# Chunk decays from the edge rows of the decay tiles, by one transpose in place of four two-column products

### Which function is being tuned?

```python
def step(carry, xs):
    hk, hv = carry
    qt, kt, vt, st, Gt = xs
    dec = jnp.exp(Gt)
    s_in = st * jnp.exp(-Gt)
    A = jnp.einsum('ebhik,ebhjk->ebhij', qt, kt) * SCALE * tril
    ok = dec * (jnp.einsum('ebhij,ebhjm->ebhim', A, s_in) + SCALE * jnp.einsum('ebhik,ebhkm->ebhim', qt, hk))
    qv = jax.nn.softmax(ok, axis=-1)
    qvg = qv * dec
    Tm = jnp.einsum('ebhim,ebhjm->ebhij', qvg, s_in) * tril
    ov = jnp.einsum('ebhij,ebhjd->ebhid', Tm, vt) + jnp.einsum('ebhim,ebhmd->ebhid', qvg, hv)
    gl = jnp.exp(Gt[..., -1, :])
    s_rem = st * jnp.exp(Gt[..., -1:, :] - Gt)
    hk = hk * gl[..., None, :] + jnp.einsum('ebhck,ebhcm->ebhkm', kt, s_rem)
    hv = hv * gl[..., :, None] + jnp.einsum('ebhcm,ebhcd->ebhmd', s_rem, vt)
    return ((hk, hv), ov)
```

### Which lines change?

The four products of `LS` with the two columns `halves` are gone, and with them the exponential that made `EF` of their sums. Instead the half-tile decays are taken from rows that exist: the last row of exp(G) is the decay of the second half, and exp(-G) x `EG` in row 0 is the decay of the first. VectorE multiplies the first 32 rows of `EN` and `EG` into partitions 0 to 63 of a new tile `EDGE`, ScalarE writes exp of the last 32 rows of G into partitions 64 to 127, TensorE transposes `EDGE` after the `OV` products, and ScalarE copies the wanted columns to `EF`. In ScalarE's order the copy of V (`KV`) now stands ahead of `SP_`; in GpSimd's order `FAC` stands behind `SLA`.

```diff
@@ gpsimd, chunk
                 if on:
-                    wait(g, S["ef"], m + 2)
-                    wait(g, S["sp"], m - 1)
-                    g.tensor_tensor(FAC[:, w, :], EF[:, 1 - w, :, 1], EF[:, w, :, 0], ALU.mult).then_inc(S["fac"], 1)
                     wait(g, S["sin"], m + 1)
                     wait(g, S["last"], m + 1)
                     wait(g, S["h_ps"], m - 1)
                     hold(g, S["turn"])
                     g.tensor_scalar(SLA[:, w], SIN[:, w], META[:, w, 3:4], 1.0, ALU.mult, ALU.mult)\
                         .then_inc(S["sla"], 1)
+                    wait(g, S["ef"], m + 2)
+                    wait(g, S["sp"], m - 1)
+                    g.tensor_tensor(FAC[:, w, :], EF[:, 1 - w, :, 1], EF[:, w, :, 0], ALU.mult).then_inc(S["fac"], 1)
@@ tensor, chunk
                 if on:
                     wait(pe, S["ls"], m + 1)
-                    mm(ps[:, 0, 0:D], cumT[:, :], LS[:, w, 0:D], start=True, stop=True)
-                    for pr in range(2):
-                        last = mm(ps[:, 0, D + 2 * pr:D + 2 * pr + 2], LS[:, w, pr * P:(pr + 1) * P], halves[:, :],
-                                  start=True, stop=True)
-                    last.then_inc(S["g_ps"], 1)
+                    mm(ps[:, 0, 0:D], cumT[:, :], LS[:, w, 0:D], start=True, stop=True).then_inc(S["g_ps"], 1)
                 m, w, on = at(2)
...
                     last.then_inc(S["ov_ps"], 1)
+                m, w, on = at(0)
+                if on:
+                    wait(pe, S["edge0"], m + 1)
+                    wait(pe, S["edge1"], m + 1)
+                    tr(ps[:, 4, 0:P], EDGE[:, :]).then_inc(S["g_ps"], 1)
@@ scalar, chunk
                     A(EG[:, :], LS[:, w, 0:D], ACT.Exp, scale=GN).then_inc(S["eg"], 1)
-                    wait(act, S["g_ps"], m + 1)
+                    wait(act, S["g_ps"], 2 * m + 1)
                     A(EN[:, :], ps[:, 0, 0:D], ACT.Exp, scale=-1.0).then_inc(S["en"], 1)
-                    wait(act, S["fac"], m)
-                    A(EF[:, w], ps[:, 0, D:D + 4].rearrange("p (a b) -> p a b", a=2), ACT.Exp).then_inc(S["ef"], 1)
+                    for pr in range(2):
+                        last = A(EDGE[64 + 32 * pr:96 + 32 * pr, :], ps[96:128, 0, pr * P:(pr + 1) * P], ACT.Exp)
+                    last.then_inc(S["edge1"], 1)
                     wait(act, S["qvg"], m - 1)
                     A(DEC[:, w], ps[:, 0, 0:D], ACT.Exp).then_inc(S["dec"], 1)
...
                     A(EO[:, :], SBO[:, :], ACT.Exp).then_inc(S["eo"], 1)
                 m, w, on = at(1)
                 if on:
+                    edge = ps[:, 4, 0:P].rearrange("p (a n) -> p a n", n=32)
+                    wait(act, S["fac"], m)
+                    wait(act, S["g_ps"], 2 * m + 2)
+                    A(EF[:, w, :, 0], edge[:, 0:2, 0], ACT.Copy)
+                    A(EF[:, w, :, 1], edge[:, 2:4, 31], ACT.Copy).then_inc(S["ef"], 1)
                     wait(act, S["st"], 2 * m)
                     wait(act, S["ov_ps"], m - 1)
+                    wait(act, S["v_ps"], m + 1)
+                    A(KV[:, w, 1, :, :], ps[:, 7, 0:D].rearrange("p (h d) -> p h d", h=HEADS), ACT.Copy)\
+                        .then_inc(S["vv"], 1)
                     wait(act, S["fac"], m + 1)
                     for pr in range(2):
                         last = A(SP_[:, w, pr], ST[:, pr], ACT.Copy, scale=FAC[:, w, pr:pr + 1])
                     last.then_inc(S["sp"], 1)
-                    wait(act, S["v_ps"], m + 1)
-                    A(KV[:, w, 1, :, :], ps[:, 7, 0:D].rearrange("p (h d) -> p h d", h=HEADS), ACT.Copy)\
-                        .then_inc(S["vv"], 1)
@@ vector, chunk
                     V.tensor_reduce(MXO[:, :], heads(OKD[:, :]), AX, ALU.max).then_inc(S["mxo"], 1)
+                m, w, on = at(1)
+                if on:
+                    wait(dve, S["en"], m + 1)
+                    wait(dve, S["g_ps"], 2 * m)
+                    for pr in range(2):
+                        last = V.tensor_tensor(EDGE[32 * pr:32 * pr + 32, :], EN[0:32, pr * P:(pr + 1) * P],
+                                               EG[0:32, pr * P:(pr + 1) * P], ALU.mult)
+                    last.then_inc(S["edge0"], 1)
+                m, w, on = at(2)
+                if on:
                     wait(dve, S["eo"], m)
                     wait(dve, S["mxo"], m + 1)
                     V.tensor_tensor(heads(SBO[:, :]), heads(OKD[:, :]), bc(MXO[:, :], HD),
                                     ALU.subtract).then_inc(S["sbo"], 1)
```

More of the change, by code:

```diff
@@ L95, in xattn_gsa_moe @@
         cumT = sb("cumT", [P, P])
-        halves = sb("halves", [P, 2])
         ones = sb("ones", [P, P])
@@ L194, in xattn_gsa_moe @@
         FAC = sb("FAC", [P, 2, 2])
+        EDGE = sb("EDGE", [P, P])
         AM = sb("AM", [P, 2, HEADS, P])
@@ L225, in xattn_gsa_moe @@
             "d_out0", "d_out1", "d_out2", "d_out3")
-        sem("iota", "cmem", "csel", "halves", "foldq", "foldw", "foldg", "m_ps", "m1", "m2")
+        sem("iota", "cmem", "csel", "edge0", "edge1", "foldq", "foldw", "foldg", "m_ps", "m1", "m2")
         sem("m1c", "vo_cb", "attn_ps", "bn1", "bn2", "cbcn", "ce", "comb", "d21", "kq", "kq_ps", "lg", "lsq", "macc",
@@ L667, in _ @@
             pe.wait_ge(S["tables"], 2)
-            pe.wait_ge(S["csel"], 4)
+            pe.wait_ge(S["csel"], 5)
             pe.wait_ge(S["foldw"], NG)
             pe.wait_ge(S["states0"], 3)
-            pe.wait_ge(S["halves"], 5)
             nexte = [pe.alloc_register("next0"), pe.alloc_register("next1")]
@@ L1037, in _ @@
             V = nc.vector
[L1038 to L1041, removed]
             dve.wait_ge(S["csel"], 4)
-            V.tensor_scalar(cumT[0:64, :], cumT[0:64, :], GN, None, ALU.subtract).then_inc(S["halves"], 1)
+            V.tensor_scalar(cumT[0:64, :], cumT[0:64, :], GN, None, ALU.subtract).then_inc(S["csel"], 1)
             dve.wait_ge(S["d_w1"], 16 * 2)
@@ L1383, in chunk @@
                 if on:
-                    wait(dve, S["g_ps"], m - 1)
+                    wait(dve, S["g_ps"], 2 * m - 2)
                     wait(dve, S["eg"], m - 1)
```

### What did one profiled run look like?

How to read it: one execution, slowest core, us unless ns; L and a number is a source line. 1 busy time by engine, 2 the same in 40 slices (tenths; PEclk the granted TensorE clock), 3 DMA queues, 4 the chain that set the end, 5 groups by cost and what they waited for, 6 DMA issues and landing times.

```text
span 1645.6 us, 44651 instructions
## 1 busy us (share of the span) xinstructions
PE 1579.6 (96%) x11915; PEld 1313.9 (80%) x11916; DVE 1202.9 (73%) x3341; ACT 1044.1 (63%) x2621; POOL 1037.9 (63%) x2341
## 2 busy tenths in 40 slices
PE   7999973999999999999999999999999999999889
PEld 6888852888888888888888888888888887888777
DVE  5999963777777777777777777777777777777623
ACT  3888871666666666666666666666666666666455
POOL 2477774566666666666666666666666666666533
PEclk9999985999999999999999999999999999999989
DMA  8677644122222222222222222222222222222166
GB/s 296 210 259 246 222 174 168 37 40 47 38 45 42 38 46 41 38 48 38 38 48 38 40 47 38 45 42 38 46 40 38 48 38 38 48 38 40 29 195 216
DMA packets 72410, 134.31 MB, mean 82 GB/s; under 512 B 9264, under 2 KB 30384, under 8 KB 71344
## 3 DMA queue, kind: packets, MB, share of 16 engines
q1 hardware_dynamic: 38080, 73.89, 15.5%
q0 software_dynamic: 29680, 51.53, 14.9%
q10 hardware_dynamic: 4608, 8.39, 1.3%
HBM read 62.97 MB, written 70.80 MB: 81 GB/s over the span
## 4 chain that ended last, share of the span: by engine, by line
PE 93%; POOL 2%; DMA 2%; issue 1%; ACT 1%; DVE 0%; SPq 0%; DVEq 0%; POOLq 0%; ACTq 0%
PE ps L796 14%; PE ps L523 14%; PE ps L747 8%; PE ps L766 6%; PE ps L787 6%; PE ps L731 5%; PE ps L784 5%; PE ps L722 5%; PE ps L763 4%; PE ps L773 4%; PE ps L739 4%; PE ps L823 3%; PE ps L775 3%; PE ps L618 2%; PE ps L637 2%; PE ps L550 1%
## 5 line engine op out<-in xcount | busy, mean ns | idle before, releaser
L469 POOL DMA_INDIRECT exp_d<-OV,IDO x135 | 229.3, 1698 | 60.2 <-issue 50.5
L796 PE MATMUL ps<-W,XT 128*128 x540 | 263.2, 610 | 1.1 <-ACT XT L962 0.9
L956 ACT ACTIVATE SG<-LS 128x256 f32<-128x256 f32 x135 | 56.3, 417 | 200.7 <-DVE LS L1387 200.7
L1370 DVE SCALAR_TENSOR_TENSOR ST<-SP_,CONT,ps 64x256 f32<-64x256 f32 x270 | 129.5, 479 | 51.8 <-PE ps L722 47.5
L443 POOL TENSOR_TENSOR FAC<-EF 128x2 f32<-128x2 f32 x135 | 26.5, 196 | 213.9 <-ACT EF L970 213.9
L747 PE MATMUL ps<-W,XT 128*128 x540 | 153.3, 407 | 0.0
L787 PE MATMUL ps<-KV,TM 128*128 128x64 f32 x1080 | 151.1, 263 | 0.0
L766 PE MATMUL ps<-SIN,AM 128*128 128x64 f32 x1080 | 150.3, 262 | 0.0
L984 ACT ACTIVATE SP_<-ST,FAC 128x256 f32<-128x256 f32 x270 | 122.5, 501 | 37.4 <-PE ps L787 37.2
L796 PEld LDWEIGHTS ps<-W,XT 128*128 128x128 f32 x540 | 92.8, 192 | 66.7 <-issue 66.7
L787 PEld LDWEIGHTS ps<-KV,TM 128*128 128x128 f32 x1080 | 143.2, 193 | 0.0
(11 more groups left out here) (236 smaller groups left out, 4676.0 us busy)
## 6 DMA issues: line engine op xcount, KB each, us to landing
X<-rows_d SPq DMA_DIRECT2D x135, 258.0 KB, 2.6
X<-in_x SPq DMA_DIRECT2D x32, 256.0 KB, 6.6
exp_d<-wtmp SPq DMA_DIRECT2D x8, 1024.0 KB, 7.8
W<-exp_d SPq DMA_DIRECT2D x32, 256.0 KB, 2.7
out<-W ACTq DMA_DIRECT2D x32, 256.0 KB, 2.4
W<-in_wfkvT SPq DMA_DIRECT2D x8, 768.0 KB, 6.7
CTX<-in_ctxT SPq DMA_DIRECT2D x16, 154.0 KB, 2.5
rows_d<-PADR SPq DMA_DIRECT2D x9, 258.0 KB, 3.4
```

Source lines behind the costliest of these rows:

```text
L469: g.indirect_dma_start(exp_d, bass.IndirectOffsetOnAxis(ap=IDO[:, w, :], axis=0), OV[:, w, :], None, compute_op=ALU.add).then_inc(S[f"d_o{ ...
L796: last = mm(ps[:, 6, :], XT[:, w, k, :], W[:, k, bass.ds(e * (3 * D), 2 * D)], start=(k == 0), stop=(k == KT - 1))
L1370: V.scalar_tensor_tensor(out=ST[q, :, :, h, :].rearrange("p a k d -> p (a k) d"), in0=SP_[q, w, :, :, h, :].rearrange("p a k d -> p (a k) ...
```

### How fast was the old version?

| | |
|---|---|
| median of 3 runs | 1648.49 us (1647.50 to 1649.37) |
| profiled execution: time / span | 1647.37 us / 1645.6 us |
| granted TensorE clock, mean | 0.98 of full speed |
| busy in the span: PE, PEld | 1579.6 us (96%), 1313.9 us (80%) |
| busy: DVE, ACT, POOL | 1202.9 (73%), 1044.1 (63%), 1037.9 (63%) |
| chain that ended last | PE 93%, POOL 2%, DMA 2% |

### What was expected?

The prediction took TensorE to bound the chunk loop: 135 passes x 0.25 us net saving = 34 us, giving 1614.5 us; with 4 us allowed for small waits it predicted 1618 us, range 1608 to 1638.

### Did it help?

The edit cost 1.8% of the run time.

The changed kernel takes 1678.06 us (1677.43 to 1679.16), the kernel before 1648.20 us beside it: ratio 1.0181, 95% interval 1.0164 to 1.0199. It is slower by 30 us, or 0.22 us in each of the 135 passes, and lies far above the forecast range.

A forecast was written before the change was run, and what follows sets the result against it.

The forecast's parts named there:

- TensorE sets the time, with a wait of only 0.3 us in 1100: Chunk loop: TensorE waits 0.3 us in total from 400 to 1500 us, so work leaving its stream shortens all 135 passes.
- What TensorE saves, 0.25 us a pass: TensorE's stream: four two-column products removed, 0.36 us, one transpose added, 0.11; net 0.25 us a pass, 34 us in all.
- GpSimd's chain moves back by about 0.5 us, the margins shrink to some 0.1 us but hold, and 4 us go to small waits: GpSimd from SIN over SLA, FAC to QTM and QVM: about 0.5 us later, margins some 0.1 us, 4 us allowed for waits.
- The slack of SP_, 1.27 us: SP_ ended at 906.30, wanted at 907.57: 1.27 us slack, less 0.25 TensorE gains, against about 1.1 us added work ahead.
- The strongest way to a slower kernel: Edge rows late at the new transpose, SP_ at its own, every pass, 0.3 us or more beyond the saving: about 1655 us; slower 0.08.

### Why was the prediction wrong?

The prediction was 1618 us, and the kernel takes 1678.06 us. The main cause: the change takes 46.6 us of work from TensorE, but brings it 77 us of waits, above all for a chain of GpSimd that had too little slack. The chain leads from VectorE's SIN over GpSimd's SLA to QVM, the operand of the product behind the next pass's sum of decays (the product of LS with cumT that opens a pass). The changed kernel with the whole edge tile constant, and with two small operations (DEN and WGT) moved out of that chain, has next to no waits and took 1601.05 us, against 1647.66 before. With the edge tile constant but the chain as the change leaves it, it took 1636.78 us: 36 us lost before any edge work is done. The edge work adds the other 41 us, and nearly all of it is the two small products that VectorE makes ahead of SIN: with these alone left out of the changed kernel it took 1638.32 us, 40 us less; with them alone added to the kernel before it took 1687.01 us in place of 1647.66. They are 0.57 us of work a pass on an engine that was idle more than a quarter of the time.

**TensorE sets the time, with a wait of only 0.3 us in 1100: right, and misread.** No wait says that no input was late. It doesn't say by how much each was early. These rows of the kernel before show the margin of QVM, the last product of GpSimd's chain:

```profile
905.18 0.48 POOL L448 TENSOR_SCALAR SLA<-SIN,META 128x256 f32<-128x256 f32 x1 [0.51 <-DVE SIN L1321]
...
911.54 0.19 POOL L431 TENSOR_TENSOR META<-ECOLB,X 128x1 f32<-128x1 f32 x1 [0.56 <-issue]
...
911.79 0.73 POOL L437 TENSOR_TENSOR QVM<-QVGT,RM 128x256 f32<-128x256 f32 x1
...
912.36 0.65 PE L773 MATMUL ps<-LS,cumT 128*128 128x256 f32 x2
...
913.21 0.47 PE L784 MATMUL ps<-SP_,QVM 128*128 128x128 f32 x2
```

QVM ends at 912.52 and is used at 913.21: 0.69 us early. By these figures the saving alone uses that up, because it counts twice. The chain starts behind the sum of decays of the pass before (902.92; SLA starts 2.26 us later), and from there to the product with QVM TensorE needed 9.44 + 0.85 = 10.29 us, a whole pass and the start of the next. Without waits it needs 9.05 + 0.49 = 9.54 us in the changed kernel, 0.75 less, while QVM ended 9.60 us after that sum. The runs bear it out: with the edge tile constant the product with QVM still stood 0.97 us behind its sum of decays in every second pass, in place of 0.49. Only every second pass is so tight: in it GpSimd stands 0.56 us ahead of this stretch (the second row; 59 of 117 passes, and the loop holds two passes a turn), and in the others QVM was 1.05 us early.

**What TensorE saves, 0.25 us a pass (0.36 for the products, less 0.11 for the transpose): right in kind, too small.** With all waits gone the changed kernel saved 46.6 us, 0.345 us a pass, and had 9.05 us between two sums of decays in its timeline against 9.44. The transpose added 0.03 us to its stretch (1.40 us in place of 1.37 from the product with QVM to that with the gate weights), and nothing up to the transposes of SIN (3.12 us in place of 3.14), not 0.11.

**GpSimd's chain moves back by about 0.5 us, the margins shrink to some 0.1 us but hold, and 4 us go to small waits: this is the step that failed.** The waits cost 77 us (1601.05 to 1678.06). The 0.1 us can be worked out for SP_ alone (1.27 us of slack, less 0.25, less 1.1 of added work, with 0.3 returned in part); QVM was given no margin of its own, and its margin was negative before any edge work. The shift of 0.5 us holds for the start of the chain and not for its end. SLA starts 2.70 us after its sum of decays in the pass ahead of the late QVM, in place of 2.26, so 0.44 us later: VectorE's two products take 0.57 us, of which a gap that VectorE had ahead of SBO takes up a part. They don't wait for EN there, which starts 0.34 us sooner behind the sum of decays than before; in the kernel before with the two products added they do, for 0.29 us, and SIN was 0.77 us later. From the start of SLA to the end of QVM it is then 7.78 us in place of 7.34. Of this SLA itself is 0.28 us, and FAC, which now stands in this chain, 0.15 (from the start of FAC to that of the next operation). Together QVM ends 10.48 us after that sum in place of 9.60, and is asked for at 9.54. With the edge tile constant FAC alone made 7.34 to 7.64 us.

SLA takes 0.76 us in place of 0.48 in passes where it starts 0.08 us ahead of VectorE's product QVG, whose two inputs are both in SBUF; in the kernel before with the two products added, where it starts 0.18 us ahead in the other passes, QVG is the one that stretches, 0.57 us in place of 0.41. The Trainium skill, page "GPSIMD Engine Reference", section "Specifications", says that GpSimd's SBUF interfaces are shared with VectorE and that VectorE instructions with two SBUF inputs contend for them; the trace agrees that the pair slows down.

The sum for the changed kernel, from its timeline: without waits two passes would take 18.11 us, and they take 19.26, 9.53 and 9.73 in turn. The chain gives this time by itself: 2.70 us to the start of SLA, 7.78 to the end of QVM, 0.13 until TensorE takes it up, 8.66 from there to the next sum of decays, 19.27 in all. Before, two passes took 18.88, so each pass is 0.19 us longer, 26 us of the 30 measured. What is late in the pass ahead of the wait lies inside this sum: 0.20 us in SP_'s transpose, and about 0.25 around the edge tile's transpose, from the QVM product to the transposes of SIN (3.37 us, where with the tile constant it was 3.12). By this sum the wait for QVM would be longer by as much without them.

**The slack of SP_, 1.27 us, would hold: wrong by a little.** SP_ ended 3.38 us after the sum of decays before and ends 4.57 after it now, 1.19 later, while TensorE asks for it 0.39 sooner; its transpose is 0.2 us late in every second pass. This is not a second order effect: with DEN and WGT moved so that TensorE never waited for QVM, the kernel still took 1676.06 us, because SP_ and the edge tile then were late in every pass. Both chains start behind the same two products on VectorE, so taking these away relieves both (40 us) while clearing one of the chains gives 2. With the edge tile constant, so that the other chain was in time, the same move of DEN and WGT gave 36 us (1636.78 to 1601.05).

**GpSimd's new order** (FAC behind SLA): with FAC put ahead of SLA again the kernel took 1693.97 us, 16 us more, because FAC then waits for the late EF with SLA behind it. So the new order is the better one here, though it puts 0.15 to 0.30 us of FAC into the chain to QVM.

**The strongest way to a slower kernel** was named, edge rows and SP_ late, at 1655 us and a chance of 8 in 100. The SP_ and edge waits are there; the larger one, QVM's, was left out of it. Its sum is not what its words say: 0.3 us of wait beyond the saving in each of 135 passes would be 1689 us, and 1655 is a wait of 0.3 us with the saving still taken off.

Left open: the edge tile's transpose starts 0.08 us later than with the tile constant (1.86 us after the sum of decays in place of 1.78), and what makes the rest of the 0.25 us around it isn't shown. And the edge products on another engine, or behind SIN, weren't tried.

### What carries over to other kernels?

Where one engine is busy without waits, read how early each of its inputs comes, in each kind of pass, before work is added on the others: a saving on the busy engine uses up that margin, and more than once where the chain reaches into the next pass (0.75 us here for 0.39 saved in a pass), and work ahead of a chain's head uses it up again. Price an insertion by when the operation behind it can start, with the wait for the new operation's own input in it, not by its duration. And when two chains start at the same operation, clearing one of them gives little, even if the wait for it goes away.

### What did the runs show of the hardware?

- Four f32 products with two columns cost TensorE 0.36 us of its stream, and one 128x128 transpose in the middle of a stream of products 0.03 us or less.
- A GpSimd tensor_scalar of 128x256 f32 took 0.48 us by itself and 0.76 us when VectorE's product of two SBUF tensors began 0.08 us after it; when that began 0.18 us after it, VectorE's took 0.57 us in place of 0.41.
- Two ScalarE exponentials of 32x128 from PSUM took 0.55 us a pass ahead of other work on ScalarE. With and without them the kernel took 1638.32 and 1636.78 us, a difference within the spread of the runs, in kernels where the wait for QVM hides them.
